# Attention score products over the 32 rows of one head, in place of zero-padded copies of the keys

## The edit

The keys `Kf` are kept for four groups, in place of two, and the padded copies, their buffer and the semaphore `alone_done` go. A score product takes the 32 partitions of its head as both operands. The products and masks of a unit stand in functions of their own, called one after the other; the mask products still contract over 128 rows (77 for the context mask of the scores), and the four mask products of a cross maxima unit become one of 308 columns.

```diff
-        Qr, Kf, Qf = sb("Qr", [P, NG, S], F16), sb("Kf", [P, 2, S], F16), sb("Qf", [P, NG, S], F16)
+        Qr, Kf, Qf = sb("Qr", [P, NG, S], F16), sb("Kf", [P, NG, S], F16), sb("Qf", [P, NG, S], F16)
...
+        def head(g):
+
+            return slice(32 * g, 32 * (g + 1))
...
-            def keys_alone(n):
-
-                kw = C if group_of(n)[0] == "cross" else S
-                pool.wait_ge(sm["kf_done"], n + 1)
-                nc.gpsimd.tensor_tensor(
-                    alone_of(n)[:, :, 0:kw], Kf[:, n % 2, 0:kw].unsqueeze(1).to_broadcast([P, GH, kw]),
-                    c16[:, K_HEAD:K_HEAD + GH].unsqueeze(2).to_broadcast([P, GH, kw]), ALU.mult)\
-                    .then_inc(sm["alone_done"], 1)
...
+            def max_products(n, u):
...
+                if u == 0:
+
+                    pe.wait_ge(sm["kf_done"], n + 1)
...
+                for e, (t0, tiles, w, c) in enumerate(parts):
+                    for t in range(t0, t0 + tiles):
+                        last = nc.tensor.matmul(bank[:, c + (t - t0) * w:c + (t - t0 + 1) * w],
+                                                Qr[head(g), i, t * P:(t + 1) * P], Kf[head(g), n % NG, 0:w],
+                                                start=(e == 0 and t == t0), stop=(ph == "late"), skip_group_check=True)
...
+            def max_masks(n, u):
...
+                if ph == "alibi":
+                    for t, _, w, c in max_units(ph)[u][1]:
+                        last = nc.tensor.matmul(bank[:, c + t * P:c + w], ident16, c16[:, K_MASK:K_MASK + w - t * P],
+                                                start=False, stop=True, skip_group_check=True)
+                    last.then_inc(sm["a_ready"], 1)
+                elif ph == "cross":
+                    nc.tensor.matmul(bank[:, 0:T * C], ident16, pen[:, b].rearrange("p t c -> p (t c)"),
+                                     start=False, stop=True, skip_group_check=True).then_inc(sm["a_ready"], 1)
+
+            def maxima(n, j, first=0, last=None):
+                for u, _ in chunk(max_units(group_of(n)[0]), MAX_CHUNK[group_of(n)[0]], j)[first:last]:
+                    max_products(n, u)
+                    max_masks(n, u)
...
+            def score_products(n, u):
...
+                for e, (k, q0, c) in enumerate(key_stages(ph)[u // 2]):
+                    for h in range(2):
+                        g = 2 * (u % 2) + h
+                        last = nc.tensor.matmul(pair_bank[0:m, use % 2, h, c:c + S - q0], Kf[head(g), n % NG, k * P:k * P + m],
+                                                Qf[head(g), i, q0:S], start=(e == 0), stop=(ph == "late"),
+                                                skip_group_check=True)
...
+            def score_masks(n, u):
...
+                if ph == "alibi":
+                    for k, q0, c in key_stages(ph)[u // 2]:
+                        for h in range(2):
+                            last = nc.tensor.matmul(pair_bank[:, use % 2, h, c:c + P], ident16, c16[:, K_MASKT:K_MASKT + P],
+                                                    start=False, stop=True, skip_group_check=True)
+                    last.then_inc(sm["s_ready"], 1)
+                elif ph == "cross":
+                    for h in range(2):
+                        last = nc.tensor.matmul(pair_bank[0:C, use % 2, h], ident16[0:C, 0:C], penT[:, b, :],
+                                                start=False, stop=True, skip_group_check=True)
+                    last.then_inc(sm["s_ready"], 1)
+
             def scores(n, j, first=0, last=None):
...
+                for u, _ in chunk(range(EXP_UNITS[group_of(n)[0]]), EXP_CHUNK[group_of(n)[0]], j)[first:last]:
+                    score_products(n, u)
+                    score_masks(n, u)
```

More of the change, by code:

```diff
@@ L48 @@
 BIAS_ROWS = 116
-K_ID, K_QH, K_QL, K_KH, K_KL, K_MASK, K_MASKT, K_HEAD, K_COLS = 0, 128, 640, 1152, 1664, 2176, 2432, 2560, 2564
+K_ID, K_QH, K_QL, K_KH, K_KL, K_MASK, K_MASKT, K_COLS = 0, 128, 640, 1152, 1664, 2176, 2432, 2560
 E_Q, E_K, E_V, E_WI, E_WH, E_COLS = 0, 128, 256, 384, 768, 1152
@@ L387, in decoder @@
         names = """row_in row_cut c_in k_in m_in out_done row_part ready_split up_high ready_pen ln_step xn_ready a_ready a_free high
-            s_ready s_free qsel_ready qr_done ksel_ready kf_done mt_ready qfin_done pv_done sums_taken v_staged alone_done
+            s_ready s_free qsel_ready qr_done ksel_ready kf_done mt_ready qfin_done pv_done sums_taken v_staged
             rec_done diag_ready x_added buffers_set gate_step gate_sub gate_exp gate_done silu_done hid_high hid_low w3_split
@@ L524, in step @@
                     root(*norm)
-                select = n + 2 < chain_end(n)
                 if ph != "late":
-                    if select:
-                        keys_alone(n + 2)
                     if ph == "cross":
@@ L544, in step @@
                 for u in range(EXP_UNITS[ph]):
-                    if u == 2 and select:
-                        keys_alone(n + 2)
                     pool.wait_ge(sm["s_free"], CREDIT + units_before(n) + u + 1)
@@ L588, in _ @@
             pool.wait_ge(sm["c_in"], 80)
-            keys_alone(0)
-            keys_alone(1)
             root("alibi", 3)
@@ L608, in _ @@
                 root("late", b)
-            keys_alone(LATE)
-            pool.wait_ge(sm["down_ready"], B * EXPERTS)
-            keys_alone(LATE + 1)
             root("late", B - 1)
@@ L679, in take_k @@
                 act.wait_ge(sm["ksel_ready"], n + 1)
-                nc.scalar.activation(Kf[:, n % 2, 0:kw], sel_bank[:, 0:kw], ACT.Identity,
+                nc.scalar.activation(Kf[:, n % NG, 0:kw], sel_bank[:, 0:kw], ACT.Identity,
                                      bias=qconst[:, NG:NG + 1]).then_inc(sm["kf_done"], 1)
@@ L1057, in take_k @@
                 dve.wait_ge(sm["ksel_ready"], n + 1)
-                nc.vector.tensor_tensor(Kf[:, n % 2], sel_bank[:], keypos[:], ALU.add).then_inc(sm["kf_done"], 1)
+                nc.vector.tensor_tensor(Kf[:, n % NG], sel_bank[:], keypos[:], ALU.add).then_inc(sm["kf_done"], 1)
             def maxima(n, j, first=0, last=None):
@@ L1489, in select_k @@
                 products(sel_bank[:, 0:kw], pairs, sm["ksel_ready"])
-            def maxima(n, j, first=0, last=None):
+            def max_products(n, u):
                 ph, b, i = group_of(n)
-                if j == 0 and first == 0:
-                    pe.wait_ge(sm["alone_done"], n + 1)
+                if u == 0:
+                    pe.wait_ge(sm["kf_done"], n + 1)
                     if n == GROUPS:
                         pe.wait_ge(sm["ready_pen"], 2 * B)
[L1498 to L1511, removed]
@@ new lines, in max_products @@
+                g, parts = max_units(ph)[u]
+                bank = take_bank(("max", n, u))
+                for e, (t0, tiles, w, c) in enumerate(parts):
[3 more added lines that the diff above has]
+                                                start=(e == 0 and t == t0), stop=(ph == "late"), skip_group_check=True)
@@ new lines, in max_products @@
+                if ph == "late":
+                    last.then_inc(sm["a_ready"], 1)
+            def max_masks(n, u):
+                ph, b, i = group_of(n)
+                bank = ring_bank[:, RING["max", n, u] % 2]
+                if ph == "alibi":
+                    for t, _, w, c in max_units(ph)[u][1]:
+                        last = nc.tensor.matmul(bank[:, c + t * P:c + w], ident16, c16[:, K_MASK:K_MASK + w - t * P],
+                                                start=False, stop=True, skip_group_check=True)
+                    last.then_inc(sm["a_ready"], 1)
+                elif ph == "cross":
+                    nc.tensor.matmul(bank[:, 0:T * C], ident16, pen[:, b].rearrange("p t c -> p (t c)"),
+                                     start=False, stop=True, skip_group_check=True).then_inc(sm["a_ready"], 1)
@@ L1520, in turn_maxima @@
                 last.then_inc(sm["mt_ready"], 1)
-            def scores(n, j, first=0, last=None):
[L1523 to L1545, removed]
@@ new lines, in score_products @@
+            def score_products(n, u):
+                ph, b, i = group_of(n)
+                if u == 0:
+                    pe.wait_ge(sm["qfin_done"], n + 1)
+                use = units_before(n) + u
+                pe.wait_ge(sm["s_free"], use + 1)
+                m = C if ph == "cross" else P
+                for e, (k, q0, c) in enumerate(key_stages(ph)[u // 2]):
[4 more added lines that the diff above has]
+                                                skip_group_check=True)
+                if ph == "late":
+                    last.then_inc(sm["s_ready"], 1)
@@ L1924, in lay_out @@
     k16[:, K_MASKT:K_MASKT + P] = later.T
-    for gg in range(GH):
-        k16[32 * gg:32 * (gg + 1), K_HEAD + gg] = 1
     k32 = np.zeros((P, 2 * P + NG + 1), np.float32)
```

## The program it belongs to

```python
# layer 0, self attention ("alibi")
scores = jnp.einsum('bhqd,bhkd->bhqk', q, k) / math.sqrt(D) + bias[None]   # bias = -slope * |i - j|
scores = jnp.where(causal[None, None], scores, -jnp.inf)
out = jnp.einsum('bhqk,bhkd->bhqd', jax.nn.softmax(scores, axis=-1), v)
# layer 0, cross attention ("cross"), 77 keys
scores = jnp.where(mask[:, None, :, :] == 0, -jnp.inf, scores)
x = jnp.einsum('bhqk,bhkd->bhqd', jax.nn.softmax(scores, axis=-1), v)
...
# layer 1, self attention ("late")
alpha = jax.nn.softmax(scores, axis=-1)
alpha = jnp.where(causal, alpha, jnp.zeros((), dtype=alpha.dtype))
Y = jnp.einsum('bhqk,bkhd->bqhd', alpha, V).reshape(b, n, d)
```

## The kernel as it stood

| | |
|---|---|
| median of 3 runs | 989.88 us (987.9 to 990.19) |
| profiled execution, its own time | 986.61 us |
| its span in the trace | 984.5 us |
| PE busy | 844.6 us (86%), 7045 matmuls |
| PEld busy | 430.0 us (44%) |
| DVE busy | 684.8 us (70%) |
| ACT busy | 549.6 us (56%) |
| POOL busy | 386.9 us (39%), of it the padded copies 68.8 + 57.6 us |
| mean granted TensorE clock | 0.958 of full speed |

### Its profile

One profiled execution on the slowest core, in us unless ns is written; L12 is line 12 of the kernel. 1 busy time (PEld: TensorE's weight loads), 2 busy tenths in 40 slices (PEclk: granted clock), 3 DMA queues, 4 the chain that ended last, 5 costly groups with the idle time before them and its releaser, 6 DMA issues.

```text
span 984.5 us, 17746 instructions
## 1 busy us (share of the span) xinstructions
PE 844.6 (86%) x7045; PEld 430.0 (44%) x7045; DVE 684.8 (70%) x1534; ACT 549.6 (56%) x797; POOL 386.9 (39%) x411
## 2 busy tenths in 40 slices
PE   2699999999889878999988799989989897999655
PEld 1245555555555445555655333333333332333324
DVE  4777777776565557888898777777777744446597
ACT  3255555565666554545553366656657476678444
POOL 2334344442244452200010556565756540522654
PEclk9999999999999999999998799999999899999857
DMA  9000000001000000000000000000000000000001
GB/s 279 31 1 2 1 1 2 1 1 50 1 2 2 1 1 1 1 1 2 1 1 1 1 2 1 1 1 2 1 1 1 1 1 1 0 0 1 0 1 44
DMA packets 3905, 10.97 MB, mean 11 GB/s; under 512 B 1110, under 2 KB 1622, under 8 KB 3491
## 3 DMA queue, kind: packets, MB, share of 16 engines
q1 hardware_dynamic: 3824, 9.83, 3.1%
HBM read 8.78 MB, written 1.05 MB: 10 GB/s over the span
## 4 chain that ended last, share of the span: by engine, by line
PE 59%; DVE 21%; ACT 8%; issue 5%; POOL 5%; DMA 1%; SPq 0%; POOLq 0%; DVEq 0%; ACTq 0%
PE sum_bank L1585 13%; PE ring_bank L1503 10%; PE pair_bank L1362 8%; DVE Mneg L1067 7%; PE pair_bank L1536 6%; PE sum_bank L1362 4%; PE sel_bank L1362 4%; PE ring_bank L1362 4%; ACT probs L697 2%; POOL ex L491 2%; DVE stats L930 2%; ACT O L649 1%; PE ring_bank L1594 1%; POOL probs L558 1%; PE pair_bank L1766 1%
## 5 line engine op out<-in xcount | busy, mean ns | idle before, releaser
L1067 DVE TENSOR_REDUCE Mneg<-ring_bank 128x1 f16<-128x512 f32 (+3 forms) x576 | 313.0, 577 | 97.3 <-PE ring_bank L1503 59.6
L697 ACT ACTIVATE probs<-pair_bank 128x1024 f32<-128x1024 f32 (+2 forms) x256 | 240.4, 969 | 119.0 <-PE pair_bank L1536 54.1
L506 POOL TENSOR_TENSOR probs<-Kf,c 128x2048 f16<-128x2048 f16 (+1 forms) x32 | 68.8, 2151 | 179.3 <-DVE Kf L1058 118.1
L550 POOL TENSOR_TENSOR diag<-probs,seen 128x256 f32<-128x256 f32 x128 | 92.7, 729 | 95.2 <-ACT probs L697 94.2
L1503 PE MATMUL ring_bank<-stage,Qr 128*128 128x512 f16 x256 | 97.7, 402 | 28.0 <-DVE Mneg L1067 20.5
L1503 PE MATMUL ring_bank<-probs,Qr 128*128 128x77 f16 (+4 forms) x512 | 99.2, 256 | 20.3 <-DVE Mneg L1067 13.3
L1585 PE MATMUL sum_bank<-probs,Vone 128*9 128x128 f32 (+4 forms) x1024 | 90.3, 436 | 1.5 <-ACT probs L697 1.0
L483 POOL TENSOR_TENSOR rstd<-rstd,half 128x4 f32<-128x4 f32 x24 | 24.3, 1012 | 148.8 <-DVE rstd L942 148.6
L755 ACT ACTIVATE probs<-pair_bank 128x512 f32<-128x512 f32 x72 | 42.6, 594 | 62.3 <-PE pair_bank L1362 62.3
L1536 PE MATMUL pair_bank<-Qf,stage 128*128 128x512 f16 x256 | 76.6, 384 | 0.5 <-ACT probs L697 0.5
L506 POOL TENSOR_TENSOR stage<-Kf,c 128x2048 f16<-128x2048 f16 x16 | 57.6, 3600 | 45.2 <-PE sum_bank L1362 31.3
(11 more groups left out here) (279 smaller groups left out, 1704.7 us busy)
## 6 DMA issues: line engine op xcount, KB each, us to landing
stage<-w_split_dram SPq DMA_DIRECT2D x1, 2304.0 KB, 15.3
w<-w_down_dram SPq DMA_DIRECT2D x1, 1152.0 KB, 5.0
x<-x_in_dram SPq DMA_DIRECT2D x4, 256.0 KB, 3.8
out_dram<-x SPq DMA_DIRECT2D x4, 256.0 KB, 2.1
c<-k_dram SPq DMA_DIRECT2D x1, 641.0 KB, 6.2
diag<-pen_in_dram SPq DMA_DIRECT2D x1, 616.0 KB
w<-penT_in_dram SPq DMA_DIRECT2D x1, 616.0 KB
we<-w_slots_dram SPq DMA_DIRECT2D x1, 576.0 KB, 16.2
```

The lines of the kernel that those rows point to most:

```text
L506: nc.gpsimd.tensor_tensor(alone_of(n)[:, :, 0:kw], Kf[:, n % 2, 0:kw].unsqueeze(1).to_broadcast([P, GH, kw]), c16[:, K_HEAD:K_HEAD + GH].u ...
L550: nc.gpsimd.tensor_tensor(diag[:, u], probs[:, u].rearrange("p (r c) -> p r c", r=2)[:, :, k * P:(k + 1) * P], seen[:].unsqueeze(1).to_bro ...
L697: nc.scalar.activation(probs[:parts, (i * units + u) % slots].rearrange("p (a b) -> p a b", a=2)[:, :, 0:width], pair[:, :, 0:width], ACT. ...
L1067: last_part = nc.vector.tensor_reduce(Mneg[:, i % 2, t:t + tiles, 32 * g + M_ROW], bank[:, c:c + tiles * w].rearrange("p (t k) -> p t k", ...
```

## Measured

The changed kernel took 1068.37 us (median of 4 runs, 1059.53 to 1084.71) against 988.89 us, or 79.5 us more. The profiled execution is that slowest one, at a mean granted clock of 0.853 where the other three had 0.867 to 0.896, so its figures by stage overstate what the clock cost.

A forecast was written before the change was run, and what follows sets the result against it. The prediction took TensorE to set the pace where the change acts; 36 us lost in alibi groups plus 8 in cross groups less 19 won in late groups made 25 us more, 1015 us, 8 times in 10 between 955 and 1048.

The forecast's parts named there:

- The direction: Whole kernel: slower, by 25 us to 1015 us; chance of slower 0.63, faster 0.32, within 0.3% 0.05.
- the reason given for it: Alibi and cross groups: changes between 32 and 128 rows, about 0.10 us each, cost more than the overlap saves.
- the sum itself: Whole kernel: 36 us lost in alibi groups plus 8 in cross groups less 19 won in late groups, 25 us.
- TensorE would set the pace in the alibi groups: Alibi groups: TensorE sets the pace, busy 92.67 of 100 us against 75.00 for VectorE.
- Changes between 32 and 128 rows would empty the array: Alibi groups: 36 changes cost 3.6 us, less 1.1 us overlap 2.5 us a group; 36 us after idle hides some.
- the other way: Strongest opposite case: a change of rows alone doesn't empty the array, only overlaps remain, near 950 us; faster 0.32.
- Products of two heads would run side by side: Score pairs: heads on different rows may overlap, the second 512-column product's 0.21 us saved; about 1.1 us an alibi group.
- The cross groups would lose 8 us: Six cross units: 12 added changes, 1.2 us, less about 0.7 us overlap and joined masks; 8 us in 16 groups.
- The late groups would win 19 us: Eight late score units: overlap saves up to 1.7 us, less about 0.7 for shape changes; 1.2 us taken for 16 groups.

## Afterwards

### Why the prediction failed

The forecast was 25 us more, between 955 and 1048 us; it came to 79.5 us more, 1068.37 us. The direction held, and the reason given for it is real, but it is the smaller part: the changes of shape do cost more than the overlap saves. The step that failed is the sum itself. It was made of durations at full clock, 0.21 us for 512 columns, and had no term for the clock, though the change takes 96 of 128 rows out of every score product. The main cause of what it missed is TensorE's granted clock, which falls when the score products use 32 of its 128 rows: without the causal and context masks, and so without changes of shape inside a unit, products of 32 rows took 1016.6 us at a clock of 0.840 to 0.857, and products of 128 rows 977.6 us at 0.938 to 0.945.

Point by point:

- TensorE would set the pace in the alibi groups. Nearly: with 18 us of TensorE's work there left out, the masks of the kernel before, the stretch shortened by 6 us only, from 193.6 to 187.3 us.
- Changes between 32 and 128 rows would empty the array, 0.10 us each, 2.5 us an alibi group after overlap. Right in kind, and in the size of one change; the other way, that a change of rows costs nothing and the time ends near 950 us, is out. A mask of 128 columns started 0.31 us after a 32-row product of 512 (0.21 us of columns). The kernel before with a tiny 32-row product put ahead of each unit, which makes the same changes and saves nothing, took 1045.4 us, 56 us more: 39 us of it in the alibi groups and 18 us in the cross groups. The net was smaller than 2.5 us: two alibi groups that ran at full clock in the changed kernel took 13.9 and 14.5 us, where they took 12.3 and 13.4 us before.
- Products of two heads would run side by side. Right: a pair of 512 columns took 0.39 us against 0.59 us. The overlap was put at 1.1 us an alibi group; at full clock one and the same alibi group took 15.0 us with the changes of shape alone, the tiny products among them, and 13.9 us in the changed kernel.
- The cross groups would lose 8 us after about 0.7 us of overlap and joined masks a group. About right at full clock: two groups took 13.6 us together, where they took 12.8 us before. But the changed kernel lost 47 us there in its profiled execution, at a clock of 0.67.
- The late groups would win 19 us. This term failed in sign: they lost 4 us. The gain is there only at full clock. Two groups that ran at 1.00 in the changed kernel took 14.2 us each, where such a group took 15.2 us before, 1.0 us against the 1.2 us forecast; TensorE had 2 us less to do in it, and half of that became idle time. Another group, at a mean clock of 0.76, took 19.2 us, and 15.6 us before.

Those groups of the changed kernel, late, one at a mean clock of 0.76 and two at full clock (stretch, its length, then PE, PEld, DVE, ACT, POOL, clock):

```profile
750.80:770.00 19.20, 17.29 (x149) 5.28 (x152) 11.54 (x21) 9.10 (x11) 5.24 (x9) 0.76 0.00 1
784.30:798.50 14.20, 12.23 (x136) 4.22 (x138) 10.96 (x20) 9.42 (x12) 6.26 (x11) 1.00 0.00 1
...
848.80:863.00 14.20, 12.23 (x136) 4.22 (x133) 10.96 (x20) 9.42 (x12) 6.27 (x11) 1.00 0.01 2
```

The first of them in the kernel before, and one without other work behind it:

```profile
654.40:670.00 15.60, 14.74 (x144) 6.21 (x136) 11.69 (x21) 8.75 (x11) 8.38 (x10) 1.00 0.01 2
670.00:685.20 15.20, 14.28 (x133) 5.76 (x132) 11.23 (x21) 11.07 (x16) 9.86 (x12) 1.00 0.01 2
```

One alibi group, the thirteenth, at full clock in the kernel before, in the changed one, in the one with the tiny products, and in the changed one with the masks of two units joined, so that a group makes 24 changes in place of 36: 12.3, 13.9, 15.0 and 12.5 us.

```profile
198.00:210.30 12.30, 11.79 (x117) 6.57 (x120) 9.24 (x23) 7.78 (x11) 5.22 (x4) 1.00 0.01 1
```
```profile
241.10:255.00 13.90, 13.66 (x117) 5.76 (x120) 9.26 (x23) 7.18 (x10) 2.19 (x2) 1.00 0.01 1
```
```profile
230.80:245.80 15.00, 14.76 (x132) 7.83 (x130) 9.21 (x22) 7.18 (x10) 5.22 (x4) 1.00 0.00 1
```
```profile
207.70:220.20 12.50, 11.68 (x116) 5.07 (x117) 9.19 (x23) 7.41 (x10) 2.19 (x2) 1.00 0.00 1
```

Two cross groups at full clock, in the kernel before and in the changed one:

```profile
247.34:260.10 12.76, 12.19 (x141) 7.00 (x135) 6.41 (x16) 9.02 (x17) 3.90 (x8) 1.00 0.01 1
```
```profile
297.78:311.37 13.59, 13.19 (x117) 6.27 (x112) 6.51 (x16) 8.98 (x17) 2.60 (x6) 1.00 0.01 1
```

From these an estimate of the shares: at full clock the change would cost 16 x 1.1 to 1.6 us, 18 to 26 us, in the alibi groups, 16 x 0.4 = 7 us in the cross groups, and win about 16 x 1.0 = 16 us in the late ones, 9 to 17 us in sum, somewhat under the forecast of 25 us. Some 60 to 70 of the 79.5 us are then the clock's. The shares rest on two groups of each kind. The kernel with joined masks agrees: at full clock its alibi group is nearly as fast as before, and yet it took 1050.8 us, 61.5 us more than the kernel before, at a clock of 0.862 to 0.880.

That it is the rows, not the overlap, was shown by two more kernels without masks. Products over 64 rows, the padded copies still made, took 1021.0 us at 0.874 to 0.888. Products over 32 rows that could not run side by side, all heads on the same rows, took 1092.4 us at 0.79 to 0.815, where a clock back near 0.94 would have spoken for the overlap. How far the changes of shape help to lower the clock of 32-row products stays open: with tiny products in a kernel of 128 rows the cross groups stood at 0.94 in place of 1.00, the alibi groups at 0.99; but the kernel of 128 rows without masks stood at 0.93 and 0.99 too. Changes between the score products and other products, such as the sums over values, are left in all these kernels.

### What to carry to other kernels

Padding a short contraction with zeros can be worth its work: in this kernel it saved the changes of shape and kept TensorE's clock up, and the zeros cost no TensorE time where nothing could run beside them. Before a row-tiled product goes between products of full height, count the changes of shape, here 0.1 us each, against the overlap, and read the granted clock of every stage after. A sum made of durations at full clock is only as good as the belief that the clock stays.

### What the runs showed that was not expected

The granted clock followed the rows that the products used. In the runs without masks, by alibi, cross and late groups, it was 0.99, 0.93, 0.97 with 128 rows; 0.92, 0.68, 0.93 with 64; 0.85, 0.61, 0.87 with 32; and in the kernel with all heads on the same 32 rows 0.74 and 0.59 in the alibi and cross groups. A fall in the cross groups of the changed kernel, in stretches of 5 us:

```profile
310.00:315.00 5.00, 5.00 (x43) 2.37 (x43) 3.06 (x8) 3.35 (x6) 0.21 (x1) 1.00 0.00 0
315.00:320.00 5.00, 3.47 (x36) 2.27 (x35) 3.36 (x15) 2.08 (x3) 0.56 (x1) 0.99 0.02 3
320.00:325.00 5.00, 5.00 (x29) 1.55 (x28) 1.40 (x3) 1.05 (x2) 2.06 (x6) 0.50 0.00 0
```

Just ahead of it TensorE had waited 1.53 us for VectorE's maxima:

```profile
319.81 0.60 PE L1510 MATMUL sel_bank<-c,Mneg 128*128 128x128 f16 x4 [1.53 <-DVE Mneg L1042]
```

The kernel before has such waits too, and kept its full clock through them (290 to 300 us, mean 1.00):

```profile
295.34 0.40 PE L1519 MATMUL sel_bank<-c,Mneg 128*128 128x128 f16 x4 [1.76 <-DVE Mneg L1067]
```

With 32-row products the clock then stayed at 0.50, 1.2 GHz, until past 340 us, though TensorE was busy in all of that time. So it is not the fall alone that differs. With 128 rows and no masks the clock fell in two cross groups too, to means of 0.59 and 0.56, and stood at 1.00 and 0.96 in the groups behind them. The first of the two, and the group behind it:

```profile
261.26:268.57 7.31, 6.68 (x44) 3.14 (x41) 2.72 (x7) 3.82 (x8) 2.15 (x5) 0.59 0.00 0
268.57:275.38 6.81, 5.31 (x51) 2.58 (x47) 4.26 (x11) 5.18 (x8) 2.96 (x6) 1.00 0.00 1
```

With 32 rows and no masks it fell in the same group as the first of these, to 0.60, and stood at 0.50 in each of the ten groups behind it.

The Trainium skill, in the closing table of "TensorE: Matmul & The Clock Gate", under "Why this matters for your kernels", says that one product with a contraction of 32 takes as long as one of 128 and that the gain lies in running such products side by side. At full clock the trace agrees: 0.38 us for one of 512 columns at either height, and 0.39 us for two side by side.
